# DMA transposes for the routed tokens, result stores from ScalarE's queue, and two buffers for the old tiles' expert rows

### What is the reference?

```python
xn = layernorm(x)                                  # x: 32 x 2048 x 1024, no affine part
q, k, v = einsum(xn, W_qkv)                        # one head of width 1024
s = softmax(q k^T / sqrt(1024)) v @ W_out^T
gates = softmax(xn @ gate_W); top 2 of 8 experts, renormalised -> cw
ffn = xn
for e in range(8):
    ffn = ffn + cw[:, e:e+1] * (relu(xn @ W1[e] + b1[e]) @ W2[e] + b2[e])   # 1024 -> 2048 -> 1024
out = x + s * silu(ffn)
```

### Which lines change?

Four places turn tokens by DMA from SyncE's queue in place of TensorE transposes with an eviction by VectorE or ScalarE: the gathered tokens of each unit (SBUF to SBUF, two of 128 x 1024 in a unit), with four buffers for the turned and eight for the gathered tokens, gathered three units ahead; the tokens of sequence 2 and those of sequence 3 (four DMAs of 512 x 1024 each, straight from `xn_scr`), which were turned within the last unit and within sequence 2's attention. The first tokens and the first hidden weights are gathered before the last 16 casts. The rows of a unit are stored from ScalarE's queue after the fourth eviction of the next unit. For the old tiles the A rows get two buffers, so that the gather of the next tile does not wait for the present one, and the sum is built in that buffer; VectorE does all four additions before the row maxima of the next query tile, and ScalarE both tanh before the exponentials.

```diff
@@ -115,18 +115,16 @@
...
         b2bc = [attn_sb[:, :].bitcast(F32), attnT[:, :].bitcast(F32)]
-        xg = [xntm[:, 0, :], xntm[:, 1, :], s_sb[:, 0, :], s_sb[:, 1, :]]
-        xT = [oldf[:, :].bitcast(BF16).rearrange("p (hc t) -> p hc t", hc=HC),
-              xa[:, 0, :].bitcast(BF16).rearrange("p (hc t) -> p hc t", hc=HC)]
-        xa_bf = xa[:, :, :].rearrange("p n h -> p (n h)").bitcast(BF16).rearrange(
-            "p (n h) -> p n h", n=8)
-        st_r3 = R[3][:, 12288:16384].rearrange("p (n h) -> p n h", n=4)
-        stage = ([xa_bf[:, i, :] for i in range(8)] + [st_r3[:, i, :] for i in range(4)]
-                 + [xntm[:, i, :] for i in range(2)] + [s_sb[:, i, :] for i in range(2)])
+        xg1 = xa[:, 1, :].bitcast(BF16)
+        xg = [xntm[:, 0, :], xntm[:, 1, :], xg1[:, 0:1024], xg1[:, 1024:2048],
+              s_sb[:, 0, :], s_sb[:, 1, :], spare[:, 0:1024], spare[:, 1024:2048]]
+        xT = [p.bitcast(BF16).rearrange("p (hc t) -> p hc t", hc=HC)
+              for p in (xa[:, 2, :], xa[:, 3, :], oldf[:, :], xa[:, 0, :])]
         nh = R[0][:, 8192:16384].bitcast(F32).rearrange("p (n h) -> p n h", n=4)
         ownf, own_yA, own_yB, old_yA = (nh[:, i, :] for i in range(4))
+        old_yA = [old_yA, xntm[:, :, :].rearrange("p n h -> p (n h)").bitcast(F32)]
         old_yB = spare[:, :].bitcast(F32)
@@ -271,11 +268,15 @@
...
                     elif j == 1:
+                        g.wait_ge(t_oh, 2 * NT)
+                    elif j == 2:
                         g.wait_ge(d_ss[0], 16 * QT)
                         g.wait_ge(d_ss[1], 16 * QT)
+                    elif j == 3:
+                        g.wait_ge(t_g, NT)
                     else:
-                        g.wait_ge(t_ft, n - 3)
-                    gather(xg[n % 4], xn_d, idx_sb[:, n:n + 1], d_xg[n % 4])
+                        g.wait_ge(d_xt[j % 4], 32 * (j // 4))
+                    gather(xg[n % 8], xn_d, idx_sb[:, n:n + 1], d_xg[n % 8])
             def hidden_weights(j):
@@ -301,23 +302,30 @@
...
                     gather(b2bc[j % 2], b2_d, bidx[:, j:j + 1], d_b2[j % 2], last_expert)
-            g.wait_ge(v_d, D_ALL)
-            g.wait_ge(v_id, 2)
+            for i in range(16 * NE):
+                cast(i)
+                if i == 14 * NE - 1:
+                    g.wait_ge(v_d, D_ALL)
+                    g.wait_ge(v_id, 2)
+                    tokens(0)
+                    tokens(1)
+                    tokens(3)
+                    hidden_weights(0)
             for k in range(4):
                 g.wait_ge(d_cast[k], 16 * 4 * NE)
-            tokens(0)
-            hidden_weights(0)
             output_weights(0)
             hidden_weights(1)
-            tokens(1)
+            tokens(2)
             for j in range(1, NU):
...
                 if j < NU - 1:
-                    tokens(j + 1)
                     hidden_weights(j + 1)
+                if j < NU - 3:
+                    tokens(j + 3)
             for s in range(4):
@@ -329,21 +337,22 @@
...
                     g.wait_ge(t_v, 96 + 32 * (i // QT))
-                    rows(old_yA, 0, i, d_yao)
+                    rows(old_yA[i % 2], 0, i, d_yao[i % 2])
                     rows(old_yB, 1, i, d_ybo)
...
                 if nxt:
+                    rows(old_yA[(i + 1) % 2], 0, i + 1, d_yao[(i + 1) % 2])
                     g.wait_ge(v_co, 4 * i + 2)
...
                     rows(own_yB, 1, 2 * QT + i + 1, d_ybw)
-                    g.wait_ge(v_co, 4 * i + 3)
-                    rows(old_yA, 0, i + 1, d_yao)
                 g.wait_ge(v_co, 4 * i + 4)
                 sl = (2 * i) % 4
-                g.tensor_add(xa[:, sl, :], xa[:, sl, :], oldf[:, :]).then_inc(p_ao, 1)
+                g.tensor_add(xa[:, sl, :], xa[:, sl, :], old_yA[i % 2]).then_inc(p_ao, 1)
+                g.wait_ge(p_ao, i + 1)
                 if nxt:
@@ -362,7 +371,7 @@
...
                     if c < 4:
-                        q.wait_ge(a_lt, QT)
+                        q.wait_ge(t_m1, HIDC * (NU - 1))
                     else:
@@ -378,10 +387,6 @@
...
                 q.dma_start(out=s_d[n * 128:(n + 1) * 128, :], in_=s_sb[:, qt % 2, :]).then_inc(d_ss[qt % 2], 16)
-            def store_y(n):
-                q.wait_ge(v_y, 2 * n + 2)
-                q.dma_start(out=y_d[n * 128:(n + 1) * 128, :], in_=ysb[:, n % 4, :]).then_inc(d_y[n % 4], 16)
             for n in range(4):
@@ -399,49 +404,56 @@
...
                 store_s(1, qt)
-            for n in range(NST - 4):
-                store_y(n)
+            def unit_features(j):
+                if j == 2:
+                    q.wait_ge(v_d, D_ALL)
+                elif j >= 4:
+                    q.wait_ge(t_m1, HIDC * (j - 3))
+                else:
+                    q.wait_ge(t_oh, 2 * NT)
+                    q.wait_ge(v_id, 2)
+                for ti in range(2):
+                    n = 2 * j + ti
+                    q.wait_ge(d_xg[n % 8], 16 * (n // 8 + 1))
+                    q.dma_start_transpose(xT[j % 4][:, :, ti * 128:(ti + 1) * 128],
+                                          xg[n % 8]).then_inc(d_xt[j % 4], 16)
+            def batch_features(b):
+                for k in range(4):
+                    q.dma_start_transpose(xf[b][:, :, k * 512:(k + 1) * 512],
+                                          xn_d[b * S + k * 512:b * S + (k + 1) * 512, :]).then_inc(d_xf[k], 16)
+            for j in range(NU):
+                unit_features(j)
             q.wait_ge(t_m1, HIDC * (NU - 1))
-            q.wait_ge(t_ft, NST)
-            def stage_load(k, lo, hi, dst):
-                q.dma_start(out=dst, in_=xn_d[(2 * QT + lo) * 128:(2 * QT + hi) * 128, :]
-                            .rearrange("(n p) h -> p n h", p=128)).then_inc(d_st[k], 16)
-            stage_load(0, 0, 8, xa_bf)
-            stage_load(1, 8, 12, st_r3)
-            stage_load(2, 12, 14, xntm[:, :, :])
-            stage_load(3, 14, 16, s_sb[:, :, :])
             q.wait_ge(d_mn, 16)
...
             q.dma_start(out=R[0][:, 8192:16384], in_=mn_d[:, 8192:16384]).then_inc(d_n, 16)
-            for n in range(NST - 4, NST):
-                store_y(n)
+            q.wait_ge(t_m2, 4 * (NU - 1))
+            batch_features(2)
             def load_s(i):
...
                 q.dma_start(out=s_sb[:, i % 2, :], in_=s_d[i * 128:(i + 1) * 128, :]).then_inc(d_sl[i % 2], 16)
-            def load_x3(i):
-                if i >= 2:
-                    q.wait_ge(t_lt, NT + QT + i - 1)
-                q.dma_start(out=xntm[:, i % 2, :],
-                            in_=xn_d[(3 * QT + i) * 128:(3 * QT + i + 1) * 128, :]).then_inc(d_x3[i % 2], 16)
-            q.wait_ge(a_lt, QT)
             for n in range(4):
...
             for i in range(2):
+                if i == 0:
+                    q.wait_ge(d_xt[(NU - 1) % 4], 32 * ((NU - 1) // 4 + 1))
                 load_s(i)
-                load_x3(i)
+            for k in range(4):
+                q.wait_ge(d_y[k], 16 * Y_STORES[k])
+            q.wait_ge(t_m2, 4 * NU)
+            q.wait_ge(t_q, 96)
+            batch_features(3)
             for i in range(2 * QT):
...
                     load_x(NT + 2 * i + 3)
-                if i < QT - 2:
-                    load_x3(i + 2)
                 sl = (2 * i) % 4
@@ -519,7 +531,6 @@
...
                         t.wait_ge(a_h, HIDC * NU)
-                        t.wait_ge(a_lt, QT)
                         t.wait_ge(d_m, 16)
@@ -528,8 +539,8 @@
...
                         t.wait_ge(v_lt, b * QT + 4 * tq + 4)
-                    elif b == 3:
-                        t.wait_ge(a_lt, 2 * QT)
+                    else:
+                        t.wait_ge(d_xf[tq], 16 * (b - 1))
                 for hc in range(HC):
@@ -610,29 +617,18 @@
...
                 o.then_inc(t_c, 1)
-            def unit_transposes(j):
-                for ti in range(2):
-                    n = 2 * j + ti
+            def hidden(j, hd):
+                if hd == 0:
                     if j == 0:
                         t.wait_ge(a_ex, 8 * QT)
-                    else:
-                        t.wait_ge(v_ft, n - 1)
-                    t.wait_ge(d_xg[n % 4], 16 * (n // 4 + 1))
-                    for hc in range(HC):
-                        o = t.transpose(pbf[2 + ti][:, hc * 128:(hc + 1) * 128],
-                                        xg[n % 4][:, hc * 128:(hc + 1) * 128], id_bf[:, :])
-                    o.then_inc(t_ft, 1)
-            def hidden(j, hd):
-                if hd == 0:
-                    t.wait_ge(v_ft, 2 * j + 2)
+                    t.wait_ge(d_xt[j % 4], 32 * (j // 4 + 1))
                     t.wait_ge(d_w1[j % 2], 16 * (j // 2 + 1))
...
                                  W1[j % 2][:, hc * DH + hd * 128:hc * DH + (hd + 1) * 128],
-                                 xT[j % 2][:, hc, :], start=(hc == 0), stop=(hc == HC - 1))
+                                 xT[j % 4][:, hc, :], start=(hc == 0), stop=(hc == HC - 1))
                 o.then_inc(t_m1, 1)
```

(100 more changed lines are left out.)

### What does the profiler show before the change?

The page is one execution under the profiler, slowest core; times in us unless marked ns, Lnnn a source line. Parts: engine busy times, 40 slices in busy tenths (PEclk is TensorE's granted clock), DMA queues, the critical chain, the costliest instruction groups (busy, mean ns, idle before and its releaser), DMA issues.

```text
span 3829.6 us, 61381 instructions; the slowest of 8 cores (3802.6 to 3829.6 us)
## 1 busy us (share of the span) xinstructions
PE 3606.3 (94%) x23602; PEld 2159.6 (56%) x23602; DVE 1177.2 (31%) x2180; ACT 1145.0 (30%) x2355; POOL 804.7 (21%) x766
## 2 busy tenths in 40 slices
PE   4999999997999999999999999999999998889886
PEld 2444444444666766766766676676666544444443
DVE  3446557331111111111111111111111027750877
ACT  1333222332222222222222222222222445543544
POOL 0000001112121122122122112112111015530554
PEclk9999999998999999999999999999999999999998
DMA  9889999999317153251442613516212228860776
GB/s 186 178 192 168 170 153 108 118 119 201 112 63 235 56 197 101 99 196 61 149 141 69 234 51 121 183 50 226 78 51 80 113 71 262 265 211 22 238 246 215
DMA packets 166363, 554.24 MB, mean 145 GB/s; under 512 B 41792, under 2 KB 42048, under 8 KB 161472
## 3 DMA queue, kind: packets, MB, share of 16 engines
q0 software_dynamic: 94560, 322.74, 37.5%
q1 hardware_dynamic: 71520, 227.57, 17.6%
HBM read 978.94 MB, written 204.47 MB: 309 GB/s over the span
## 4 chain that ended last, share of the span: by engine, by line
PE 57%; DMA 30%; DVE 7%; issue 4%; POOL 1%; ACT 1%; DVEq 0%; POOLq 0%; ACTq 0%; SPq 0%
PE pb L650 25%; PE pb L633 24%; DMA w1s<-w 12%; DMA w2s<-w 8%; DMA r<-y_scr,pos_i 4%; PE pb L534 3%; DVE oldf L1100 3%; PE pb L554 3%; DVE r L1100 2%; DMA s_sb<-xn_scr,idx_sb 2%; PE pb L622 2%; DVE asc L951 2%; DMA r<-wk 1%; DMA r<-woT 1%; DMA xntm<-xn_scr,idx_sb 1%
## 5 line engine op out<-in xcount | busy, mean ns | idle before, releaser
L650 PE MATMUL pb<-r 128*128 128x512 bf16 x4544 | 995.8, 380 | 1.5 <-issue 1.5
L864 ACT ACTIVATE r<-pb,b1g 128x256 bf16<-128x256 f32 x1136 | 478.0, 471 | 1602.1 <-PE pb L633 1602.1
L650 PEld LDWEIGHTS pb<-r 128*128 128x128 bf16 x4544 | 442.5, 98 | 523.7 <-issue 6.6
L633 PE MATMUL pb<-oldf,r 128*128 128x256 bf16 x4608 | 514.1, 273 | 3.3 <-DMA r<-w1s,widx 3.3
L633 PE MATMUL pb<-xa,r 128*128 128x256 bf16 x4480 | 494.8, 273 | 0.0
L633 PEld LDWEIGHTS pb<-oldf,r 128*128 128x128 bf16 x4608 | 451.5, 98 | 64.5 <-issue 3.8
L608 PE MATMUL pb<-r,attnT 128*128 128x512 bf16 x2048 | 464.5, 384 | 19.5 <-ACT attnT L808 19.5
L633 PEld LDWEIGHTS pb<-xa,r 128*128 128x128 bf16 x4480 | 438.4, 98 | 58.2
L567 PE MATMUL pb<-r 128*128 128x512 bf16 x2048 | 467.6, 388 | 2.2 <-ACT r L785 2.2
L263 POOL DMA_INDIRECT r<-w2s,widx x71 | 70.5, 993 | 1499.4 <-ACT r L864 1455.7
L608 PEld LDWEIGHTS pb<-r,attnT 128*128 128x128 bf16 x2048 | 199.8, 99 | 259.4 <-issue 37.9
(11 more groups left out here) (150 smaller groups left out, 2610.3 us busy)
## 6 DMA issues: line engine op xcount, KB each, us to landing
y_scr<-r SPq DMA_DIRECT2D x142, 512.0 KB, 2.6
xa<-x SPq DMA_DIRECT2D x128, 512.0 KB
w1s<-w POOLq DMA_DIRECT2D x64, 512.0 KB, 11.4
w2s<-w POOLq DMA_DIRECT2D x64, 512.0 KB, 9.6
out<-xa SPq DMA_DIRECT2D x64, 512.0 KB, 4.4
s_scr<-s_sb SPq DMA_DIRECT2D x32, 256.0 KB, 8.7
s_sb<-s_scr SPq DMA_DIRECT2D x32, 256.0 KB
xn_scr<-xntm SPq DMA_DIRECT2D x31, 256.0 KB, 12.8
```

Of the source, the lines that this page charges most:

```text
L633: o = t.matmul(pb[hd % 4 // 2][:, (hd % 2) * UT:(hd % 2 + 1) * UT], W1[j % 2][:, hc * DH + hd * 128:hc * DH + (hd + 1) * 128], xT[j % 2][: ...
L650: o = t.matmul(pb[4 + 2 * ti + half][:, :], hbuf[:, hd, ti * 128:(ti + 1) * 128], W2[j % 2][:, hd * H + half * 512:hd * H + (half + 1) * 512],
L864: s.activation(hbuf[:, hd, :], pb[hd % 4 // 2][:, (hd % 2) * UT:(hd % 2 + 1) * UT], AF.Relu, bias=b1g[:, j % 2, hd:hd + 1]).then_inc(a_h, 1)
```

### How long did it take before?

| what | value |
|---|---|
| median of the runs | 3819.73 us |
| the profiled execution's own time | 3831.21 us |
| its span, slowest core | 3829.6 us |
| spans of the eight cores | 3802.6 to 3829.6 us |
| mean granted TensorE clock | 0.984 to 0.988 |
| PE busy | 3606.3 us (94%) |
| DVE busy | 1177.2 us (31%) |
| ACT busy | 1145.0 us (30%) |
| POOL busy | 804.7 us (21%) |
| DMA queue software_dynamic (GpSimd) | 322.74 MB, 37.5% of 16 engines |
| DMA queue hardware_dynamic (SyncE) | 227.57 MB, 17.6% |

### What happened to the run time?

The edit saved 1.4% of the run time.

The kernel after took 3772.2 us, the median of its runs, against 3821.7 us before: 50 us less, where 112 us were forecast. Some runs are disturbed (one die shows a lower clock and takes some per cent longer); over the undisturbed runs alone the medians are 3765.5 and 3819.7 us, and every ratio given here is of such runs. The ratio is 0.986, with a 95% interval of 0.9823 to 0.9898: the kernel after is faster by 1.4%.

A forecast was written before the change was run, and what follows sets the result against it. TensorE was taken to bound the routed units. Terms of 63 + 14 + 14 + 32 - 5 = 118 us less gave 3,702 us, put at 3,710 for ScalarE's stores, range 3,650 to 3,790 us.

The forecast's parts named there:

- the units' transposes: In the routed units: sixteen TensorE transposes of 0.89 us per unit move to the DMA, 63 us less over 71 units.
- the other turned tiles: Batches 2 and 3: 32 tiles turned by DMA, each costing half as much, 14 us less, mostly on TensorE's path.
- earlier gathers ahead of the units: Before the units: TensorE's idle waits of 13.6 and 14.6 us go; half of 28 us counted, 14 us less.
- the last two loops: Query tiles of the last two batches: VectorE's 2.62 us wait goes, 1 us less a tile, 32 us over 32 tiles.
- a wait at their start: Batch 2's first queries wait for its transposed tokens: 5 us given back.
- the stores from ScalarE's queue: In each unit ScalarE must issue two stores between evictions; the likeliest time was therefore put at 3,710 instead of 3,702 us.
- the strongest rival: In the units: DMA transposes hold SyncE's queue 16 us each, ending near 3,995 us; slower by over 2% had chance 0.12.

### Why was the prediction right in its direction and wrong in its size?

The forecast was 3,710 us. Its sum has five terms: 63 us for the units' transposes, 14 for the other turned tiles, 14 for earlier gathers ahead of the units, 32 for the last two loops, less 5 for a wait at their start, 118 us in all; 8 us were put on top of the time for the stores from ScalarE's queue. The kernel took 3772.2 us, within the range of 3,650 to 3,790 but 50 us faster instead of 112.

**The main cause of the gain** is the transposes that left TensorE in the units: a unit takes 27.79 us instead of 28.68, and from the third unit to the end of the units the kernel takes 1919.0 us instead of 1992.4 on the mean of the cores, 73.4 us less. This holds all that the last unit gave, too, where sixteen tiles had been turned between the hidden matmuls. It is 5 us more than the terms for the two gave; 2.4 us of that are waits for gathered tokens, which the kernel before had in this stretch on the mean of its cores and the kernel after has not.

**The doubts about the DMA side did not come true.** No row had priced a DMA transpose; the strongest rival took 16 us each in SyncE's queue. (Its sum of 3,995 us leaves out the 5 us given back and comes to 4,000 us.) The median transpose lands in 3.2 us and takes that queue 1.3 us. Beside the gathers of a new expert's weights some took 15 to 47 us to land, but three units ahead they are never waited for in the run of units. The stores from ScalarE's queue cost TensorE nothing either: it never waits for ScalarE in the units, and a unit is shorter by just the 0.89 us. The queries of sequences 2 and 3 never wait for turned tokens: the stage of queries and values is 119.7 us before and after, so the 5 us set aside for it were not needed.

**The step that failed was the term for the last two loops.** The forecast read a wait of 2.62 us of VectorE for the old A rows and took 1 us a tile, 32 us, to be the gain from removing it. The loops became 3.3 and 4.3 us longer instead; the 7 us there from TensorE's sixteen turned tiles did not show either. With the old combination put back into the changed kernel the two loops took 8.9 us less (580.7 instead of 589.6 us), and 3.3 us less where both kernels also had the first units' transposes issued earlier (580.5 and 583.8 us). So the new combination did not gain 32 us in them but cost 3 to 9. Where the wait went can be added up from one tile. Before, VectorE waited 2.62 us, and the four additions took 2.16, 1.28, 1.28 and 1.28 us: 8.6 us. After, they take 1.30, 4.11, 1.28 and 1.28 us with a wait of 1.13 us for the own A rows: 9.1 us. Before, half of GpSimd's sum (3608.94 to 3611.29 us) ran while VectorE waited for a gather anyway, and the addition behind the wait was held by the other half: it ended at 3612.38 us, 1.09 us after the sum. With the rows there in time, VectorE starts its second addition before that sum, and it ends 1.09 us after the sum again (3583.97 and 3585.06 us). What the removed wait freed, the held addition took.

The Trainium skill, "SBUF — State Buffer", section "Who interferes with whom", says that a VectorE instruction with two SBUF inputs contends with a GpSimd instruction that reads SBUF, through a lock and not by sharing bandwidth. The traces agree that the two contend: the addition took 1.34 us beside a GpSimd sum of 8 columns and 4.11 us beside one of 1024 that itself took 2.35 us.

**Behind that stood a second limit of about the same size**: the gather of the own A rows is issued behind GpSimd's sum of the old tile, and VectorE now wants the rows before the row maxima and not after them. Two runs each took one limit away and gained nothing to speak of. With the gather ahead of the sum a tile still took 18.3 us, as both old additions were now stretched to over 3 us. With GpSimd's own sum cut to 8 columns it took 19.2 us, as VectorE waited 5.03 us for the rows. With both together it fell to 16.47 us and the two loops from 589.6 to 527.7 us. So the loops were bound by VectorE's chain with GpSimd in it, and the change removed one link while it lengthened two. (The two kernels with the cut sum leave out most of the own tiles' residual; they show where the time goes and are no faster way to the same result.)

**The term for the start was too large as well.** The forecast took earlier gathers to remove two waits of together 28 us and counted half of that, 14 us. From the last transposes of the attention to the third unit it took 96.7 us before and 93.7 after, and 2.7 of these 3 us are three units' transposes. The first unit even started later after the last transposes, 25.2 us instead of 19.7 on the mean of the cores. On the slowest core the tokens had landed over 90 us before they were turned, but SyncE issued their transposes behind the last store of the attention, which waits for the last context; the first unit then waited 11.0 us on the slowest core and the second 12.0 us. With the first two units' transposes issued four stores earlier, the first unit started 16 us sooner after the last transposes, and the third 18 us sooner in one run and 8 us in another, since the output weights came next: up to 33.5 us of waiting for them. One likely reason why they come late, not tested alone, is that the early gather of 4 MB holds up the casts: on core 7 the third cast behind it came only after a gap of 23.9 us, and the gather of the output weights was issued at 922.3 us instead of 913.1 us.

**What is left** is the difference between cores, and the slowest core sets the time. On the mean of the cores the part behind the attention became 69 us shorter, and the profiled executions differ by 59 us (3829.6 and 3770.6 us), because the slowest core lies 24 us above the mean after the change and 14 us before. Of these 24 us, 11.3 are one wait: in the middle of its units the slowest core waited for the output weights of a new expert, whose gather took 37 us. No other core waited so in that execution, nor any in the profiled execution before; in two of the runs that altered the changed kernel a single core lost 9.3 and 10.7 us in the same way. Another 9 us are the last loop: two cores took 310 us for it, the others 296 to 300 us. In a tile of one of the two the own A rows were waited for 2.73 us, against 1.13 us in the tile of another core, and on the mean of the last 15 tiles for 2.1 and 2.3 us, against 1.3 to 1.6 us on the others. With the gather of these rows put ahead of GpSimd's sum all eight cores took 299.5 to 300.8 us. That fits a late gather through which the loop feels the DMA's spread. But the changed loops also ran in 295.1 to 299.6 us on all cores in another execution, so it does not show each time.

### What carries over to other kernels?

When a wait of VectorE is removed, look at what GpSimd does in that same interval: here additions with two SBUF inputs beside a GpSimd sum lasted until about 1.1 us after the sum's end, whenever they started, and the time gained turned into a longer instruction that shows up as busy. A chain with two constraints of similar length answers to neither edit alone, so test them together before calling either harmless. And work put on another engine's queue inherits that program's order: a transfer behind a store that waits for the last result is not early, however early its data came.

### What did the runs show of the hardware?

- A DMA transpose of 128 x 1024 bf16 from SBUF to SBUF landed 3.2 us after its issue in the median; the pair of one unit, issued while GpSimd's queue moved 13.74 MB, most of it gathered weights, took SyncE's queue 42.83 us and landed 47 us after its issue.
- A VectorE addition of 128 x 1024 in f32 took 1.28 us alone, 3.1 to 3.4 us when it began within 0.3 us after the start of a GpSimd sum of 2.35 us, and 4.11 us when it began 0.67 us before such a sum and 0.44 us after the start of a 1.09 us gather issue. In the kernel before and in the changed one every addition of over 1.6 us on cores 0, 3 and 7 ended 1.09 to 1.10 us after the GpSimd sum beside it.
- The Trainium skill, "SBUF — State Buffer", section "Who interferes with whom", says that issue order decides which of the two blocks. By the recorded starts it is not so here: the addition that had begun first was the one that ended late (3583.97 and 3585.06 us), and the measurement decides. Whether the gather issue before it, or the sum, held it first can't be told from these runs, but with the sum cut to 8 columns and the same gather issue it took 1.34 us.
- The cores of one execution, with equal work, spread by 41 us after the change and by 27 us before.
